# A token stage with attention and eight experts: factors and z worked out chunk by chunk inside attention, expert weights multiplied onto z

## The chip, the cores and the metric

The kernel runs on one core of a Trainium2 chip. The metric is the time of one execution on the device in microseconds (us). Before the change it is 1619.62 us, the median of three runs.

## The reference, cut to what matters

A Fourier operator turns an image batch into h of 64 x 64 x 64, which is joined with text tokens to 64 x 96 tokens of 64 features, 6144 in all. Then come an attention step and a mixture of experts:

```
def _L0_attn_ref(feats):
    f = _l2norm(feats.reshape(B * N, C))
    attn = softmax(f @ f.T, axis=-1)
    return _l2norm(f * 0.8 + (attn @ f) * (1.0 - 0.8))

def _L0_ffn_ref(x, Wg, bg, bias, W1, b1, W2, b2):
    x_flat = x.reshape(-1, D_MODEL)
    topk_vals, topk_idx = top_k(x_flat @ Wg + bg + bias, 2)
    topk_w = softmax(topk_vals, axis=-1)
    combine = (one_hot(topk_idx, NUM_EXPERTS) * topk_w[..., None]).sum(axis=1)
    h = relu(einsum('td,edh->teh', x_flat, W1) + b1)
    y = einsum('teh,ehd->ted', h, W2) + b2
    return einsum('ted,te->td', y, combine)

h = concatenate([tok_ref(x), txt], axis=1)
h = h + attn_ref(layernorm(h))
h = h + ffn_ref(layernorm(h))
```

Features 64, hidden width 128, 8 experts. All experts are computed for all tokens, and the combine weights (zero for six of the eight) select.

## The kernel before, in words

`operator_stage` (up to about 916 us) is the Fourier operator and is not touched. `token_stage` holds the tokens as 48 tiles of 128 (NT), in 6 chunks of 8 tiles (NC), and has one hand-written stream of instructions per engine; the order of the work is the order in these streams, and semaphores link them.

**Start.** SyncE (`block.sync`) loads the tokens and, after GpSimd's zeroing, 18 small loads (weights of gate and experts, biases, selection table `sel`), all on the semaphore `small`. VectorE centers and scales the tokens to f, TensorE turns them to `ft`, and VectorE prepares `unit`, `bgb`, `order` and `sel` before its first attention work.

**Attention.** The scores are symmetric. For chunk ci (columns) the program runs over the tiles of the later chunks and then its own (`TILES`, 168 tiles). Per tile: TensorE `scores` (L1381), ScalarE exponential in two halves (L1301), TensorE `mix` (L1397), which adds up the output of chunk ci. For a tile outside its own chunk VectorE also transposes the exponentials (`turned_exp`, L1095); after 8 of them (a group, 15 groups) TensorE runs the cross product `mix_across` (L1412) that gives chunk cj its share, and VectorE adds it to `acc` (`accumulated`). At the end of a chunk VectorE copies the output (`attended`, L1085), TensorE turns it (`turn`, L1422), and VectorE stores it to `att`. The first group of a next chunk is followed by `products` of the finished one: reductions for dot products.

**Handover.** After the last tile, `weights(EARLY)` works out from the dot products, for the first five chunks, the factors of the blend, of the residual and of the second layer norm (two square roots on ScalarE, L1278); `normalized(0)` makes z of chunk 0, TensorE turns it (`turn_z`, L1444), `gate` makes the logits (L1451), `weights(LATE)` handles the last chunk, `ranked(0)` picks the two best experts (L1164 to L1179), ScalarE `ratio` takes an exponential (L1327), `combined(0)` makes the weights, TensorE turns them (`turn_weights`, L1460) and ScalarE stores them (`rows_of_weights`).

**Expert loop.** 6 chunks x 8 experts. Per expert k:

```
up(k)        TensorE  hidden = W1 x turned z, two halves of 512 tokens    L1478
spread(k)    TensorE  weights of expert k over 128 rows, two matmuls      L1489
hidden(k)    ScalarE  relu(hidden + b1), two instructions                 L1334
weighted(k)  VectorE  hw = spread weights x relu, two instructions        L1215
down(k)      TensorE  y += W2 x hw                                        L1498
```

`down(k - 1)` stands after `spread(k)`. Between experts stands the work for the next chunk: `turn_z`, `gate`, `turn_weights`, `shift` (turn of the combine table, L1466), `shift_out` (second bias, L1471), and `turn_y` (L1505) for the chunk before; all of it uses PSUM bank 7 one after the other, ordered by the semaphore `side_free`. On VectorE stand `normalized`, `ranked`, `combined`, `grown` (adds the attention residual to the tokens), `shifted`, `collected` and `finished` between the multiplications.

Of the kernel before, what the change touches and what calls it, by code (L numbers as in the profile page):

```python
# [13 lines left out]
P = 128  # L14
# [52 lines left out]
def constant_table():  # L67
# [45 lines left out]
    for e in range(E):  # L113

        t[[e, E + e], T_SEL + P * e:T_SEL + P * (e + 1)] = 2.0 ** -10
# [764 lines left out]
def token_stage(nc, A, h_d, out):  # L880

    with ExitStack() as ctx:
# [10 lines left out]
        EARLY = slice(0, NT - 8)  # L893
        LATE = slice(NT - 8, NT)
# [9 lines left out]
        hw = late[:, 5120:7168].rearrange("p (k r n) -> p k r n", k=2, r=2)  # L904
        zz = late[:, 7168:8192].rearrange("p (k t d) -> p k t d", k=2, t=8)
# [12 lines left out]
        w2 = sb("w2", [P, E, D])  # L918
        wg2 = sb("wg2", [P, 2, E])
        b1 = sb("b1", [P, E])  # L920
# [27 lines left out]

        def across(n):

            return sum(TILES[m][1] // 8 != TILES[m][0] for m in range(n))

        def groups_of(ci):
# [5 lines left out]
        wt_mm, wt_ok, sel_ok = (sem(n) for n in ("wt_mm", "wt_ok", "sel_ok"))  # L959
        ct_mm, b_mm = sem("ct_mm"), sem("tb_mm")  # L960
        h_mm, h_ok, wb_mm, hw_ok, y_mm, y_ok, yt_mm = (sem(n) for n in (
            "th_mm", "th_ok", "wb_mm", "hw_ok", "ty_mm", "ty_ok", "yt_mm"))
        side_free = sem("side_free")
        o_ok, o_st = sem("o_ok"), sem("o_st")
        N_LD, N_SMALL = 4, 18

        def side_z(c):

            return 5 * c if c < 2 else 6 * c - 1

        def side_y(c):

            return min(10 + 6 * c, 35)
# [4 lines left out]
        def _(sp):  # L978
# [7 lines left out]
            for r in range(2):  # L986
                sp.dma_start(w1[64 * r:64 * r + 64, :, :], A["ew1"].rearrange("e c h -> c e h")).then_inc(small, 16)
                sp.dma_start(wg2[64 * r:64 * r + 64, r, :], A["wg"]).then_inc(small, 16)
                sp.dma_start(sel32[32 * r:32 * r + 32, :], A["table"][0:32, T_SEL:T_END]).then_inc(small, 16)
# [3 lines left out]
            sp.dma_start(b1[:, :], A["eb1"]).then_inc(small, 16)  # L993
# [21 lines left out]
        @block.gpsimd  # L1015
        def _(pool):
            g = nc.gpsimd
            g.memset(wg2[:, :, :], 0.0)
            g.memset(cwh[:, :, :, :], 0.0)
            g.memset(b2d[:, :, :], 0.0).then_inc(zeroed, 1)  # L1020
        @block.vector
        def _(dve):
# [47 lines left out]
            then(v.tensor_tensor(unit[:, 1, :], st[:, 4, :], st[:, 2, :], ALU.mult))  # L1070
            then(v.tensor_tensor(unit[:, 2, :], st[:, 6, :], st[:, 6, :], ALU.mult))
            then(v.tensor_tensor(unit[:, 2, :], unit[:, 2, :], unit[:, 0, :], ALU.mult))
            then(v.tensor_scalar(unit[:, 3, :], unit[:, 2, :], 0.64, None, ALU.mult))
            then(v.tensor_scalar(unit[:, 2, :], unit[:, 2, :], 0.8, None, ALU.mult))
            dve.wait_ge(small, 16 * N_SMALL)
            then(v.tensor_tensor(bgb[:, 0, :], bgb[:, 0, :], bgb[:, 1, :], ALU.add))
            for i in range(E):
                v.memset(order[:, i:i + 1], float(E - i))
            v.tensor_copy(idh[:, :], idt[:, :])
            v.tensor_copy(sel[:, :], sel32[:, :]).then_inc(sel_ok, 1)  # L1080

            def attended(ci):
                T = slice(8 * ci, 8 * ci + 8)
                dve.wait_ge(pv_mm, ENDS[ci] + 1)
                v.tensor_copy(ot[:, :], ps[:, 3, :]).then_inc(ot_ok, 1)  # L1085
                dve.wait_ge(ot_mm, ci + 1)
                v.tensor_copy(att[:, T, :].rearrange("p (h s) d -> p s h d", h=2),
                              ps[:, 7, :].rearrange("p (s h d) -> p s h d", s=4, h=2)).then_inc(att_ok, 1)
# [31 lines left out]
            def weights(T):  # L1120

                fa, aa = dots[:, 0, T], dots[:, 1, T]
                norm, inv_g, ff08, ff064 = (unit[:, i, T] for i in range(4))
                s, q, k, t = (st[:, i, T] for i in range(4))
                alpha, beta, grow_f, grow_a = (mixw[:, i, T] for i in range(4))
# [6 lines left out]
                then(v.tensor_tensor(t, fa, ff08, ALU.add))  # L1132
                dve.wait_ge(root_ok, n_root[0])
# [11 lines left out]
                then(v.tensor_tensor(alpha, grow_f, inv_g, ALU.add))  # L1145
                dve.wait_ge(root_ok, n_root[0])
# [4 lines left out]
            def normalized(c):  # L1151
                T = slice(8 * c, 8 * c + 8)
                if c >= 2:
                    dve.wait_ge(zt_mm, c - 1)
                v.tensor_tensor(zz[:, c % 2, :, :], f[:, T, :], wide(mixw[:, 0, T]), ALU.mult)
                part = tmp[:, 16 + 8 * (c % 2):24 + 8 * (c % 2), :]
                then(v.tensor_tensor(part, att[:, T, :], wide(mixw[:, 1, T]), ALU.mult))
                v.tensor_tensor(zz[:, c % 2, :, :], zz[:, c % 2, :, :], part, ALU.add).then_inc(z_ok, 1)  # L1158

            def ranked(c):  # L1160
# [7 lines left out]
                dve.wait_ge(side_free, side_z(c) + 2)  # L1168
# [53 lines left out]
            def finished(c):  # L1222
                T = slice(8 * c, 8 * c + 8)
                dve.wait_ge(yt_mm, c + 1)
                dve.wait_ge(side_free, side_y(c))
# [3 lines left out]
                dve.wait_ge(side_free, side_y(c) + 1)  # L1229
                dve.sem_inc(o_ok, 1)  # L1230

            for g in range(len(GROUPS)):
                ci, cj = GROUPS[g]
                for j in range(8):
                    turned_exp(g, j)
                if cj == ci + 1 and ci >= 1:
# [4 lines left out]
            products(NC - 2)  # L1241
            attended(NC - 1)
            weights(EARLY)
            normalized(0)
            products(NC - 1)
            weights(LATE)
            ranked(0)
            combined(0)
            for c in range(NC):
                for i in range(E):  # L1250
                    weighted(E * c + i)
                    if i == 0 and c >= 1:
                        collected(c - 1)
                    if i == 0 and c == 0:
                        grown(0)
                    if i == 1:
# [4 lines left out]
                        if c + 1 < NC:  # L1261
                            normalized(c + 1)
                    if i == 3 and c + 1 < NC:
                        ranked(c + 1)
                    if i == 4 and c + 1 < NC:
                        combined(c + 1)
                    if i == 6 and c + 1 < NC:
                        grown(c + 1)
# [6 lines left out]
        def _(act):  # L1275
# [18 lines left out]
            for n in range(len(TILES)):  # L1294
                for h in range(2):
                    act.wait_ge(s_mm, 2 * n + h + 1)
                    if n >= 6 and h == 0:
                        act.wait_ge(pv_mm, n - 5)
                        if across(n - 5):
                            act.wait_ge(te_ok, across(n - 5))  # L1300
# [300 lines left out]
```

## Time and profile before

| | us |
|---|---|
| median of 3 runs (lowest, highest) | 1619.62 (1617.04, 1621.36) |
| profiled execution, its own time | 1614.46 |
| its span, first to last instruction | 1612.6 |
| TensorE matmul busy | 1389.8 (86%) |
| VectorE busy | 1014.3 (63%) |
| ScalarE busy | 642.9 (40%) |
| attention's main loop | 954.2 to 1415.3 |
| handover | 1415.3 to 1440.9 |
| expert loop, to the last down | 1440.9 to 1606.8 |

PE is TensorE, DVE VectorE, ACT ScalarE, POOL GpSimd, SP SyncE; a q behind a name is its queue of DMA issues. Times of rows are counted from the first instruction of the profiled execution. A matmul in 32-bit floats shows as two instructions.

### The profile page before, as it was taken

What the parts mean: (1) busy time and instruction counts of PE and PEld (TensorE: products, weight loads), DVE (VectorE), ACT (ScalarE), POOL (GpSimd) and SP (SyncE); (2) the same over time, 40 slices, a digit from 0 to 9 for tenths busy, and PEclk for the clock granted to TensorE, in tenths of its full rate; (3) what the DMA queues carried; (4) which work ended last, traced back from release to release, by engine and by line L of the source; (5) the groups of instructions that cost most, each with busy time, mean ns of one, the idle gap of its engine ahead of it and who ended that gap; (6) DMA issues with size and microseconds to landing.
All of it is one profiled execution on the core that took longest, in us unless ns stands there. A gap on an engine that the chain in (4) does not pass through costs nothing. (4 is left out here: it accounts for less than half of the span.)

```text
span 1612.6 us, 45299 instructions
## 1 busy us (share of the span) xinstructions
PE 1389.8 (86%) x20052; PEld 557.5 (35%) x20052; DVE 1014.3 (63%) x1225; ACT 642.9 (40%) x867; POOL 278.8 (17%) x395
## 2 busy tenths in 40 slices
PE   3959989898898998987777269999999999958887
PEld 1614334243342433423422044343433433323232
DVE  2448888888878888875669263425435252367775
ACT  0215444454454443533535043434344344423433
POOL 3615325053160431502300000000000000000000
PEclk9969999999999999987879579999999999969999
DMA  5543646456365563644430311010010100000000
GB/s 87 151 91 104 167 105 190 106 145 167 101 179 124 137 170 91 172 120 110 120 46 9 74 34 26 2 28 1 2 27 2 28 1 1 1 1 7 7 14 13
DMA packets 112729, 119.42 MB, mean 74 GB/s; under 512 B 67844, under 2 KB 96740, under 8 KB 111256
## 3 DMA queue, kind: packets, MB, share of 16 engines
q1 hardware_dynamic: 97176, 78.76, 20.2%
q0 software_dynamic: 15360, 37.77, 8.7%
q8 instruction: 160, 2.62, 0.7%
q14 instruction: 33, 0.27, 0.1%
HBM read 75.44 MB, written 35.80 MB: 69 GB/s over the span
## 5 line engine op out<-in xcount | busy, mean ns | idle before, releaser
L432 ACT ACTIVATE r<-ps 128x2048 f32<-128x2048 f32 x128 | 240.4, 1878 | 298.1 <-PE ps L754 293.7
L553 DVE STREAM_TRANSPOSE rt<-r 128x2048 f32<-128x2048 f32 x128 | 291.4, 2278 | 4.1 <-ACT r L432 2.6
L1301 ACT ACTIVATE e<-ps_tok 128x512 f32<-128x512 f32 x336 | 182.4, 595 | 278.4 <-PE ps_tok L1381 278.4
L1381 PE MATMUL ps_tok<-ft 64*128 64x512 f32 x672 | 190.3, 641 | 0.9 <-DVE ft L1065 0.9
L1397 PE MATMUL ps_tok<-e,f 128*64 128x512 f32 x672 | 181.0, 617 | 0.2 <-ACT e L1301 0.2
L1095 DVE STREAM_TRANSPOSE turned_e<-e 128x1024 f32<-128x1024 f32 x120 | 145.1, 1232 | 55.4 <-ACT e L1301 55.4
L568 DVE STREAM_TRANSPOSE field<-ps 128x1024 f32<-128x1024 f32 x128 | 157.9, 1234 | 26.2 <-PE ps L743 25.0
L754 PE MATMUL ps<-field,tab 24*64 24x512 f32 x2048 | 152.5, 650 | 24.1 <-ACT r L432 19.3
L743 PE MATMUL ps<-zt,tab 48*64 48x192 f32 x2048 | 119.5, 351 | 29.4 <-DVE field L568 14.5
L782 PE MATMUL ps<-rt,gsel 128*32 128x512 f32 x1024 | 137.1, 658 | 4.6 <-DVE qacc L562 3.2
L371 POOL TENSOR_SCALAR wch<-wch,tab 128x384 f32<-128x384 f32 x96 | 120.7, 1258 | 72.9 <-DMA wch<-in_fwt 52.1
L363 POOL DMA_DIRECT2D wch<-in_fwt x96 | 57.1, 595 | 431.3 <-PE ps L709 431.1
L523 DVE STREAM_TRANSPOSE tt<-ps 128x512 f32<-128x512 f32 x192 | 123.8, 683 | 11.5 <-PE ps L629 9.9
L629 PE MATMUL ps<-r,tab 64*32 64x512 f32 x1536 | 106.4, 611 | 14.7 <-DVE qacc L562 14.7
L743 PEld LDWEIGHTS ps<-zt,tab 48*64 48x64 f32 x2048 | 73.2, 140 | 102.1 <-issue 48.8
L1412 PE MATMUL ps_tok<-turned_e,fi 32*64 32x256 f32 x3840 | 107.4, 376 | 0.0
L365 POOL DMA_DIRECT2D wch<-in_fwt x192 | 100.5, 528 | 4.9 <-issue 4.7
L709 PEld LDWEIGHTS ps<-spec,wch 64*64 64x64 f32 x4608 | 82.3, 136 | 54.0 <-issue 47.9
L1334 ACT ACTIVATE turned_e<-ps_tok,b 128x512 f32<-128x512 f32 x96 | 60.8, 684 | 91.9 <-PE ps_tok L1478 91.9
L1412 PEld LDWEIGHTS ps_tok<-turned_e,fi 32*64 32x64 f32 x3840 | 88.3, 131 | 24.5 <-issue 12.2
L1381 PEld LDWEIGHTS ps_tok<-ft 64*128 64x128 f32 x672 | 51.0, 184 | 130.5 <-ACT e L1301 119.1
L395 ACT COPY zc<-ps 128x384 f32<-128x384 f32 x96 | 46.0, 479 | 123.7 <-PE ps L709 123.7
(191 smaller groups left out, 1225.4 us busy)
## 6 DMA issues: line engine op xcount, KB each, us to landing
wch<-in_fwt POOLq DMA_DIRECT2D x96, 192.0 KB, 3.1
wch<-in_fwt POOLq DMA_DIRECT2D x192, 96.0 KB, 3.5
modes_scratch<-zo SPq DMA_DIRECT2D x96, 192.0 KB, 3.3
rs<-new_modes_scratch SPq DMA_DIRECT2D x72, 192.0 KB
new_modes_scratch<-rr SPq DMA_DIRECT2D x24, 432.0 KB
zt<-modes_scratch SPq DMA_DIRECT2D x16, 576.0 KB, 8.9
fi<-f SPq DMA_DIRECT2D x80, 64.0 KB, 2.0
zt<-modes_scratch SPq DMA_DIRECT2D x16, 288.0 KB
```

The source lines that it names most:

```text
L432: nc.scalar.activation(r[:, n % 2, :, :], ps[:, 0:4, :], ACT.Relu).then_inc(r_ok, 1)
L523: last = v.transpose(tt[:, slot, :, j, :, :].rearrange("p b o c -> p b (o c)"), ps[:, 6 + j, :].rearrange("p (xo n x) -> p n xo x", xo=8, ...
L553: v.transpose(rt[:, n % 3, :, :], r[:, n % 2, :, :]).then_inc(rt_ok, 1)
L568: v.transpose(field[:, n % 2, :, :, :, :].rearrange("p xo j n x -> p (j n) xo x"), ps[:, 4:6, :].rearrange("p j (n c) -> p (j n) c", c=32) ...
L743: last = mm(dst[:, :, :, 12 * ri:12 * ri + 12], ea[unit % 2][ri][rows, :], src, start=True, stop=True)
L754: last = mm(ps[64 * j:64 * j + 64, q, :].rearrange("p (xo n) -> p xo n", xo=8), db[rows, :], src, start=True, stop=True)
L782: last = mm(ps[32 * w:32 * w + 32, 6, :], gsel[:, 2 * l + g, :], src, start=(g == 0), stop=(g == 1))
L1095: v.transpose(turned_e[:, j, :], e[:, n % 6, :]).then_inc(te_ok, 1)
L1301: nc.scalar.activation(e[:, n % 6, 512 * h:512 * h + 512], ps[:, (2 * n + h) % 3, :], ACT.Exp).then_inc(exp_ok, 1)
L1381: mm(ps[:, (2 * n + h) % 3, :], ft[rows, j * P:j * P + P], ft[rows, i0:i0 + 512], start=True, stop=True).then_inc(s_mm, 1)
L1397: last = mm(ps[64 * h:64 * h + 64, 3, :], f[:, j, :], e[:, n % 6, 512 * h:512 * h + 512], start=(n == 0), stop=last_of)
L1412: last = mm(ps[out:out + 64, 4 + a, 0:256].rearrange("p (j r) -> p j r", r=32), fi[rows, ci % 2, b % 4, b // 4, :], turned_e[rows, :, 32 * ...
```

## The change

Six parts.

1. **Weights onto z.** Since a weight w is not negative, w x relu(a) = relu(w x a). `weighted(k)` now multiplies the spread weights with turned z into `zw` (one product of 128 x 512, four buffers), `up(k)` reads `zw`, `down(k)` reads the relu directly.
2. **Bias and last feature.** z has mean zero over its features, so feature 63 is minus the sum of the others: row 63 of W1 is subtracted from the other rows (`w1d`, `wgd`), row 63 of z is set to 1 and row 63 of `w1` holds the bias. `hidden(k)` is one relu over 1024 columns without a bias. For that four more small loads, w1 over 63 partitions, and the bias in elements of 4 bytes.
3. **One spread.** `sel` is block-diagonal over 64 rows: one matmul instead of two, in a bank of its own (4 + k % 2).
4. **Order of the loop.** `up(k + 1)`, `spread(k + 3)`, `down(k)`; the work between experts at other places (list `SIDE`).
5. **Factors inside attention.** `weights` is cut into `norms`, `spreads` and `factors`; with `products`, `grown` and `normalized` they are done for chunks 0 to 3 in the groups of the following chunks, where ScalarE takes the roots behind the second tile after a group. Those of chunks 4 and 5 (`LATE`) are done in the expert loop. z overwrites `att`.
6. **Chunk 0 ranked in attention.** In the last eight tiles (`TAIL`) TensorE turns z of chunk 0, makes its logits and turns its weights. VectorE's preparation of small tables, with its wait on `small`, moves behind the transposes of the first group.

```
-                rows = slice(32 * r, 32 * r + 16)
-                last = mm(ps[:, 4 + r, :], sel[rows, P * i:P * i + P], wth[rows, c % 2, :], start=True, stop=True)
+            mm(ps[:, 4 + k % 2, :], sel[:, P * i:P * i + P], wth[:, c % 2, :], start=True, stop=True).then_inc(wb_mm, 1)
...
         def weighted(k):
             dve.wait_ge(wb_mm, k + 1)
-            dve.wait_ge(h_ok, k + 1)
-            if k >= 2:
-                dve.wait_ge(y_mm, k - 1)
-            for r in range(2):
-                last = v.tensor_tensor(hw[:, k % 2, r, :], ps[:, 4 + r, :], hb[:, k % 2, r, :], ALU.mult)
-            last.then_inc(hw_ok, 1)
+            if k >= 4:
+                dve.wait_ge(h_mm, k - 3)
+            v.tensor_tensor(zw[:, k % 4, :], ps[:, 4 + k % 2, :], zt[:, k // E, :], ALU.mult).then_inc(zw_ok, 1)
...
-            for r in range(2):
-                last = nc.scalar.activation(hb[:, k % 2, r, :], ps[:, 2 * (k % 2) + r, :], ACT.Relu,
-                                            bias=b1[:, k % E:k % E + 1])
+            nc.scalar.activation(hb[:, k % 2, :, :], ps[:, bank:bank + 2, :], ACT.Relu).then_inc(h_ok, 1)
...
+            sp.dma_start(w1[rows, :, :], ew1[0:D - 1]).then_inc(small, 16)
+            sp.dma_start(w1[64 * r + D - 1:64 * r + D, :, :], A["eb1"].rearrange("h e -> e h")[None, :, :],
+                         allow_slow_non_contiguous=True).then_inc(small, 16)
+            sp.dma_start(w1d[rows, :, :], ew1[D - 1:D].broadcast_to([D - 1, E, HID])).then_inc(small, 16)
...
         for g in range(len(GROUPS)):
+            first, second = ci >= 1 and cj == ci + 1, ci >= 1 and cj == ci + 2
+            for j in range(4):
                 turned_exp(g, j)
+            if first:
+                products(ci - 1)
+                norms(T)
+            if second:
+                grown(ci - 1)
+                normalized(ci - 1)
+            for j in range(4, 8):
+                turned_exp(g, j)
+            if g == 0:
+                prepared()
+            if first:
+                spreads(T)
             accumulated(g)
+            if first:
+                factors(T)
...
+                if i == 4 and c == 0:
+                    products(NC - 1)
+                    norms(LATE)
+                if i == 7 and c == 0:
+                    spreads(LATE)
+                if i == 3 and c == 1:
+                    factors(LATE)
+                if i == 5 and NC - 2 <= c + 2 < NC:
+                    grown(c + 2)
+                    normalized(c + 2)
                 if i == 7 and c + 1 < NC:
                     shifted(c + 1)
...
+            if n == TAIL:
+                turn_z(0)
+            if n == TAIL + 2:
+                gate(0)
+            if n == TAIL + 6:
+                turn_weights(0)
+        turn_z(1)
+        spread(0)
+        spread(1)
         turn(NC - 1)
```

TensorE, from the last tiles of attention to the first experts. Before (`L1397` is the attention product, `L1422` the turn of its output, `L1444` the turn of z, `L1451` the logits, `L1460` the turn of weights, `L1478` up, `L1489` spread, `L1498` down):

```order
L1381 MATMUL ps_tok<-ft 128x512 x2
L1397 MATMUL ps_tok<-e,f 64x512 x4
L1422 MATMUL ps_tok<-idt,ot 128x128 x4
L1444 MATMUL ps_tok<-idt,turned_e 64x128 x8
L1451 MATMUL ps_tok<-wg,turned_e 128x16 x4
L1460 MATMUL ps_tok<-idh,cwh 32x128 x8
L1478 MATMUL ps_tok<-turned_e,w 128x512 x2
L1489 MATMUL ps_tok<-wth,sel 128x512 x2
L1466 MATMUL ps_tok<-idt,cw 64x128
L1478 MATMUL ps_tok<-turned_e,w 128x512 x2
L1489 MATMUL ps_tok<-wth,sel 128x512 x2
L1498 MATMUL ps_tok<-turned_e,w 64x512 x2
```

Of the change (`L1451` is now the attention product, `L1488` the turn of z, `L1495` the logits, `L1504` the turn of weights, `L1476` the turn of the output, `L1523` up, `L1532` spread, `L1540` down):

```order
L1488 MATMUL ps_tok<-idt,att 64x128 x8
...
L1495 MATMUL ps_tok<-wg,turned_e 128x16 x4
...
L1504 MATMUL ps_tok<-idh,cwh 32x128 x8
L1451 MATMUL ps_tok<-e,f 64x512 x2
L1488 MATMUL ps_tok<-idt,att 64x128 x8
L1532 MATMUL ps_tok<-wth,sel 128x512 x2
L1476 MATMUL ps_tok<-idt,ot 128x128 x4
L1523 MATMUL ps_tok<-turned_e,w 128x512 x2
L1532 MATMUL ps_tok<-wth,sel 128x512
L1523 MATMUL ps_tok<-turned_e,w 128x512 x2
L1532 MATMUL ps_tok<-wth,sel 128x512
L1540 MATMUL ps_tok<-turned_e,w 64x512 x2
```

Between the first three of these rows attention's scores and products go on. Turn of z, logits and turn of weights of chunk 0 have moved ahead of the last product, and a second up now stands between an up and its down.

VectorE, at the end of chunk 0 of the expert loop of the change (`L1240` is `weighted`, `L1158` to `L1169` are `spreads` of the last two chunks, `L1233` is `shifted`, `L1244` is `collected`):

```order
L1152 TENSOR_TENSOR st<-dots,unit 128x16
L1240 TENSOR_TENSOR turned_e<-ps_tok,turned_e 128x512 x3
L1158 TENSOR_SCALAR st<-st 128x16
L1159 RECIPROCAL st<-st 128x16
L1160 TENSOR_SCALAR mixw<-st 128x16
...
L1169 TENSOR_TENSOR mixw<-mixw,unit 128x16
L1233 TENSOR_TENSOR tok<-tok,ps_tok 128x512
L1244 COPY ot<-ps_tok 128x512
L1240 TENSOR_TENSOR turned_e<-ps_tok,turned_e 128x512
```

Twelve small operations stand there ahead of the addition of the shift; before the change they stood in the handover.

## Rows read from the trace of the kernel before

**Rows 1.** Busy time by stretch: length, then PE, PEld, DVE, ACT, POOL, clock, DMA share, GB/s
```profile
954.20:1415.30 461.10, 460.87 (x5220) 175.77 (x5220) 188.80 (x204) 182.66 (x338) 0.00 (x0) 1.00 0.05 13
1415.30:1440.90 25.60, 7.00 (x40) 5.26 (x40) 18.53 (x78) 4.22 (x8) 0.00 (x0) 0.59 0.00 0
1440.90:1450.10 9.20, 9.20 (x29) 2.43 (x27) 5.57 (x9) 3.46 (x7) 0.00 (x0) 0.65 0.01 2
1450.10:1606.80 156.70, 134.30 (x651) 44.54 (x649) 111.48 (x248) 64.25 (x112) 0.00 (x0) 1.00 0.02 9
```

**Rows 2.** Order of time, the handover: start, length, engine, line, out<-in, [idle before <-releaser]
```profile
1415.31 1.08 PE L1397 MATMUL ps_tok<-e,f 128*64 128x512 f32 x4 [0.16 <-ACT e L1301]
...
1425.91 2.85 PE L1444 MATMUL ps_tok<-idt,turned_e 128*64 128x128 f32 x16 [8.01 <-DVE turned_e L1158]
...
1433.61 0.23 DVE L1164 TENSOR_TENSOR lg<-ps_tok,bgb 128x64 f32<-128x64 f32 x1
...
1436.94 1.28 ACT L1327 ACT_TABLE_LOAD   x1 [3.95 <-DVE top L1179]
...
1440.93 2.08 PE L1478 MATMUL ps_tok<-turned_e,w 64*128 64x512 f32 x4
```

**Rows 3.** Order of time, the last experts of the last chunk
```profile
1600.56 1.13 PE L1478 MATMUL ps_tok<-turned_e,w 64*128 64x512 f32 x4
...
1601.63 0.39 PE L1489 MATMUL ps_tok<-wth,sel 16*128 16x512 f16 x2
1601.74 1.27 ACT L1334 ACTIVATE turned_e<-ps_tok,b 128x512 f32<-128x512 f32 x2 [1.55 <-PE ps_tok L1478]
...
1601.94 1.08 PE L1498 MATMUL ps_tok<-turned_e,w 128*64 128x512 f32 x4
...
1602.95 1.13 PE L1478 MATMUL ps_tok<-turned_e,w 64*128 64x512 f32 x4
1603.10 1.29 DVE L1215 TENSOR_TENSOR turned_e<-ps_tok,turned_e 128x512 f32<-128x512 f32 x2 [1.53 <-issue]
...
1604.44 0.39 PE L1489 MATMUL ps_tok<-wth,sel 16*128 16x512 f16 x2 [0.36 <-DVE turned_e L1215]
...
1606.83 1.08 PE L1498 MATMUL ps_tok<-turned_e,w 128*64 128x512 f32 x4 [0.99 <-DVE turned_e L1215]
```

**Rows 4.** Groups by line on TensorE, 1450.2 to 1606.7: five of each piece between experts
```profile
L1444 PE MATMUL ps_tok<-idt,turned_e 128*64 128x128 f32 x80 | 7.8, 277 | 4.0 <-DVE turned_e L1158 4.0
L1471 PE MATMUL ps_tok<-b2d,cwt 64*128 64x512 f32 x10 | 5.6, 641 | 0.9 <-ACT cwt L1322 0.9
L1451 PE MATMUL ps_tok<-wg,turned_e 128*128 128x16 f32 x40 | 5.3, 265 | 2.6 <-ACT turned_e L1282 2.6
L1505 PE MATMUL ps_tok<-idt,ot 128*128 128x128 f32 x20 | 3.3, 286 | 0.0
L1460 PE MATMUL ps_tok<-idh,cwh 128*32 128x128 f16 x40 | 2.0, 219 | 1.8 <-DVE cwh L1193 1.8
L1466 PE MATMUL ps_tok<-idt,cw 128*64 128x128 f32 x5 | 1.5, 298 | 2.5 <-ACT wth L1316 2.5
```

**Rows 5.** Order of time, the last group of attention (chunks 4 and 5)
```profile
1365.38 1.25 DVE L1095 STREAM_TRANSPOSE turned_e<-e 128x1024 f32<-128x1024 f32 x1 [0.82 <-ACT e L1301]
...
1373.66 1.25 DVE L1095 STREAM_TRANSPOSE turned_e<-e 128x1024 f32<-128x1024 f32 x1 [0.82 <-ACT e L1301]
...
1377.58 7.16 PE L1412 MATMUL ps_tok<-turned_e,fi 32*64 32x256 f32 x256
...
1377.78 0.68 DVE L1118 TENSOR_REDUCE dots<-tmp 128x8 f32<-128x512 f32 x1
```

**Rows 6.** Order of time, VectorE's first accumulation in attention
```profile
981.94 1.23 DVE L1103 COPY acc<-ps_tok 128x1024 f32<-128x1024 f32 x1 [9.95 <-PE ps_tok L1412]
```

**Rows 7.** DMA from 916 to 950 (packets, MB, share of 16 engines), and the last small load's issue
```profile
q1 hardware_dynamic: 3296, 2.72, 31.0%
...
927.21 0.43 SPq L995 DMA_DIRECT2D bgb<-in_bias  x1
```

More of the change, by code:

```diff
@@ L1069, in _ @@
             v.tensor_tensor(stack[:, :], idt[:, 0:D], idt[:, D:2 * D], ALU.add)
[L1070 to L1074, printed above, removed]
@@ new lines, in gate, with turn_weights @@
+            def gate(c):
+                side("gate", c)
+                for t in range(4):
+                    last = mm(ps[:, 7, 2 * E * t:2 * E * t + 2 * E], zt[:, c, P * t:P * t + P],
+                              wg2[:, :, :].rearrange("p r e -> p (r e)"), start=True, stop=True)
+                last.then_inc(lg_mm, 1)
+            def turn_weights(c):
+                side("rows", c)
+                pe.wait_ge(cw_ok, c + 1)
+                for t in range(8):
+                    r, s = t // 4, t % 4
+                    last = nc.tensor.transpose(ps[32 * r:32 * r + 32, 7, 64 * s:64 * s + 64].bitcast(F16), cwh[:, c % 2, t, :],
+                                               idh[:, :])
+                last.then_inc(wt_mm, 1)
@@ new lines, in shift, with shift_out, up @@
+            def shift(c):
+                side("turned", c)
+                nc.tensor.transpose(ps[0:64, 7, 0:P], cw[:, 8 * c:8 * c + 8, :].rearrange("p t e -> p (t e)"), idt[:, :]
+                                    ).then_inc(ct_mm, 1)
+            def shift_out(c):
+                side("shift", c)
+                mm(ps[:, 7, :], cwt[:, :], b2d[:, :, :].rearrange("p t d -> p (t d)"), start=True, stop=True).then_inc(b_mm, 1)
+            def up(k):
+                pe.wait_ge(zw_ok, k + 1)
+                if k >= 2:
+                    pe.wait_ge(h_ok, k - 1)
+                for r in range(2):
+                    rows = slice(64 * r, 64 * r + 64)
+                    last = mm(ps[:, 2 * (k % 2) + r, :], w1[rows, k % E, :], zw[rows, k % 4, :], start=True, stop=True)
+                last.then_inc(h_mm, 1)
@@ new lines, in spread, with down @@
+            def spread(k):
+                c, i = k // E, k % E
+                if i == 0:
+                    pe.wait_ge(side_free, freed("rows", c))
+                if k >= 2:
+                    pe.wait_ge(zw_ok, k - 1)
+                mm(ps[:, 4 + k % 2, :], sel[:, P * i:P * i + P], wth[:, c % 2, :], start=True, stop=True).then_inc(wb_mm, 1)
+            def down(k):
+                c, i = k // E, k % E
+                pe.wait_ge(h_ok, k + 1)
+                if i == 0 and c >= 1:
+                    pe.wait_ge(y_ok, c)
+                for r in range(2):
+                    last = mm(ps[64 * r:64 * r + 64, 6, :], w2[:, i, :], hb[:, k % 2, r, :], start=(i == 0), stop=(i == E - 1))
+                last.then_inc(y_mm, 1)
@@ L1422, in turn, with turn_y @@
+            def turn_y(c):
+                side("y", c)
+                pe.wait_ge(y_ok, c + 1)
+                for s in range(4):
                     last = nc.tensor.transpose(ps[:, 7, P * s:P * s + P], ot[:, P * s:P * s + P], idt[:, :])
-                last.then_inc(ot_mm, 1)
+                last.then_inc(yt_mm, 1)
             scores(0)
```

320 lines of the change are left out of this document (152 added, 168 removed).

## The prediction, made before the changed kernel ran

> **What bounds the kernel now.** I read the stages first, from a view that adds up each engine's busy time by stretch [rows 1]. Attention's main loop (954 to 1415 us) has TensorE busy for 460.87 of 461.10 us at a granted clock of 1.00: nothing can be gained there, and anything that holds TensorE up is lost. The handover (1415.3 to 1440.9) has it busy for 7.00 of 25.60 us at 0.59. The expert loop (1440.9 to 1606.8) has it busy for 143.5 of 165.9 us, with VectorE at 117 and ScalarE at 68. So there are 18.6 us idle in the handover and 22.4 us idle in the expert loop after 1450.1, and the rest there is TensorE work.
>
> Then the handover in order of time [rows 2]. It is a chain. The last attention product starts at 1415.31. VectorE works out the factors and z of chunk 0, and TensorE turns z only at 1425.91 and then takes the logits, VectorE ranks from 1433.61, ScalarE loads a table (1.28 us) at 1436.94 for one small exponential, the weights are turned, and the first expert starts at 1440.93. TensorE waited for nearly all of it, and its granted clock fell.
>
> Then two experts of the last chunk, where no other work is mixed in [rows 3]. On TensorE: "up" at 1600.56, "spread" at 1601.63, "down" at 1601.94, next "up" at 1602.95. That is 1.07 + 0.31 + 1.01 = 2.39 us. The next expert's spread stands at 1604.44 instead of 1604.02: it waits 0.36 us (by the row) for VectorE, whose two multiplications into hw take 1.29 us and can only begin when both ScalarE's relu (1.27 us) and the spread are done. That round (up, relu, multiply, down) is what the loop is held by besides TensorE.
>
> **The handover.** In the changed order, turning z of chunk 0, its logits and its weights stand between attention tiles, and so lengthen TensorE's attention work by their own time: 1.56 + 1.06 + 0.40 = 3.0 us [rows 4]. The last product then starts at 1418.3. After it come that product (1.0), turning z of chunk 1 (1.5), two spreads (0.5) and the turn of the last attention output (0.6, as the 3.3/5 of the like line in [rows 4]): the first up at 1421.9 instead of 1440.93, **19.0 us earlier**. VectorE's part (copy of the output and first multiplication, 512 columns each at 0.7) fits beside the turns. Ranking of chunk 0 (3.3 us, 1433.61 to the table load at 1436.94) runs beside four more attention tiles, and ScalarE's exponential there needs no table load, as it stands among exponentials.
>
> **The experts.** The weight now goes onto z: one product of 128x512 on VectorE (half of 1.29 us) instead of two, before "up" and no longer between relu and down. Up stands one expert ahead of down, and spread three ahead. Relu is one instruction over 1024 columns without a bias, at most the 1.27 us of the two; from the end of an up to its down there are now a down, an up and a spread, 2.3 us. So neither ScalarE (at most 1.3 + 0.2 of 2.3 us) nor VectorE is in the way, and TensorE's own 2.39 us per expert counts, with one change: spread is one matmul of 64 rows, not two of 16. No row shows that one. Half of the pair's 0.31 is 0.16 and the whole is the other bound; I take the middle, 0.24, so 2.32 us. 48 experts make 111.4 us; the first two spreads are counted above (-0.5), and the last down is not part of the sum to its start (-1.0): 109.9 us.
>
> At this place the Trainium skill, "TensorEngine Tiling (Array Packing)", Key Properties, says that a change of tiling mode drains TensorE. The old spread (16 rows) stood between two other shapes, the new one has the 64 rows of up. By that rule the spread would cost less than the middle, towards 0.16, and the time would be some 4 us less; the traces so far have no row for it.
>
> **The work between experts** is TensorE's too, and all of it stays [rows 4]: four turns of z at 1.56, five logits at 1.06, five turns of weights at 0.40, six of the combine table at 0.30, six shifts at 1.12, five turns of y at 0.66: 25.3 us. These are busy times, in which ends overlap the next start (1.08 busy for 1.01 between starts of a down in [rows 3]); some 31 pieces at 0.1 us give back 3: 22.3 us.
>
> **New waits.** Bank 7 of PSUM is used by these pieces in a fixed order, so a turn of z (expert 7 of a chunk) must wait until VectorE has added the shift. In chunks 1 to 3 VectorE has a multiplication ahead of that: it ends about 2.0 us after the expert's first up starts, the addition 0.7 us later, and TensorE is there after 2.32: 0.5 us each. In chunk 0, twelve small operations for the factors of chunks 4 and 5 stand ahead (0.24 us each, 18.53/78 in [rows 1]): 2.0 + 2.9 + 0.7 = 5.6 against 2.32, 3.3 us. Sum 4.8, I take 5.0 with bounds 0 and 15. The other lumps on VectorE are up to 5 us (products and norms of the last chunk; residual and z of chunks 4 and 5, seven operations of 512 columns at 0.7 as in [rows 5]; ranking 3.3): multiplications are issued three experts, nearly 7 us, ahead of the up that needs them, so TensorE is not held. ScalarE has four more table loads of 1.28 us in the loop; it has about 1 us per expert to spare and a relu that is needed one to two experts later, so I cost them at nothing. Were that cover gone, they would cost 5 us.
>
> **In attention.** Before, eight transposes of a group are followed by chunk products; now products (3.6 us, from 1374.9 to the end of the row at 1377.78) and norms (7 x 0.24) stand after the fourth. In the last group the transposes end at 1374.9 and the cross product starts at 1377.58 [rows 5]. With 5.3 us inserted after the fourth (it ends at 1366.6) and four left at 1.25 each: 1366.6 + 5.3 + 5.0 = 1376.9, 0.7 us before it is needed. The two roots on ScalarE need two table loads; they fall in the cross product of 7.16 us, in which no exponential can run. Root, twelve operations, root and two loads are 1.28 + 0.3 + 2.9 + 0.3 + 1.28 = 6.1 us. Both hidden, so zero, with the rest of the factors, residual and z of chunks 0 to 3 on a VectorE that was busy for 189 of 461 us.
>
> **The small loads** are 22 instead of 18, and VectorE now waits for them after its first eight transposes (which end at 981.94 - 9.95 = 972.0) and holds the first accumulation behind the wait, which is due at 981.94 [rows 6]. The bias becomes a row of w1, fetched in elements of 4 bytes: 2 x 1024 packets; w1 and its last row, two times each over 63 partitions, 2016 more of 512 bytes, 1024 of them new. Between 916 and 950 the queue moved 3296 packets in 31.0% of 16 x 34 us, 51 ns each [rows 7]. 4064 x 51 ns is 207 us for one engine, 13 us over sixteen. The last small load was issued at 927.6; four more at 0.6 us make it about 931. Spread over sixteen they land by 945: hidden.
> Here a rule speaks against the change. The Trainium skill, "DMA: Bandwidth & Descriptors", section on why a DMA increments its semaphore by 16, says that a DMA uses the largest number of engines up to 16 that divides the outermost sizes: 63 partitions give 9. By that the estimate is 23 us and landing near 955, hidden as well; if something leaves one engine, it is the rival below.
>
> **The sum.** First up 1421.9; experts 109.9, work between 22.3, waits 5.0: the last down starts at 1559.1 instead of 1606.83 [rows 3], and what follows it is as before. That is **47.7 us less**. Against the profiled execution (span 1612.6, its time 1614.46) it gives 1566.8; the median of the three runs is 1619.62, 5.2 us above it, and the forecast is set against the median: 1619.6 - 47.7 = **1572 us**.
>
> **Rivals.**
> (a) VectorE's lumps hold the experts after all: one late multiplication stops up, spread and down together. For it: the row that waits 0.36 us, and 22.4 us idle after 1450.1 now. Against it: the distance of three experts. If the idle time stayed at 22 instead of 5: 1572 + 17 = 1589.
> (b) The clock falls at the handover. Now it is 0.59 there and 0.65 for the 9.2 us behind it, where an up takes 2.08 us against 1.13 [rows 1, 2, 3]. The changed order leaves no idle stretch over about 1 us, so I doubt it. If some 9 us ran at half clock and then cost 6 more: 1578.
> (c) Attention is held: the 0.7 us of margin is missed by as much in the seven groups that get new VectorE work: +5, 1577.
> (d) **Slower**: the small loads run on one engine. Then they land at 931 + 207 = 1138 instead of before 982, and VectorE, with the accumulation and all transposes behind its wait, stops attention for 156 us: 1728. It decides the sign from a landing after 982 + 48 = 1030. For it: one-partition targets and 4-byte elements; against it: the 3296 packets of that stretch took 168 us of engine time inside 34 us, so loads over 64 and 128 partitions are spread.
> (e) The change does not shorten anything, since the loop is held by something that no row names: 1620.
>
> **How the numbers follow.** Forecast 0.58, (a) 0.20, (b) 0.08, (c) 0.08, (d) 0.04, (e) 0.02. Range: the spread's price gives 4 us either way, fewer waits 5 down, (a) the upper end: 1563 to 1590, which leaves out (d), (e) and tails. A measurement of this kernel can tell about 0.3% (5 us) from no change. Faster 0.94, same 0.02, slower 0.04.
>
> **What would show it.** Right: the first up within 1420 to 1424 and granted clock at 1.00 there; experts of the last chunk 2.3 us apart; full chunks about 23 us apart; an idle stretch of some 3 us before the turn of z at the end of chunk 0; cross products starting at the same times as before. Wrong: waits of TensorE for VectorE's multiplication in most chunks (a), ups of over 2 us (b), the end of attention later than 1419.5 (c), or VectorE idle near 975 to 1130 (d).

## The result, and the profile after

| | us |
|---|---|
| before, median of 4 | 1618.91 (1617.04 to 1621.36) |
| changed, median of 4 | 1563.57 (1557.57 to 1578.22) |
| ratio, 95% interval | 0.9671 [0.9600, 0.9742] |
| changed again, six runs beside eleven of before | 1566.56 against 1619.89, ratio 0.9685 [0.9658, 0.9713] |
| span of the profiled execution | 1558.2 (before 1612.6) |

The change is faster by 3.15% in the closer comparison, 51 us (46.5 to 55.4). The forecast was 1572 with 47.7 us gained.

First the stages of the changed kernel, busy time by stretch, with the columns of [rows 1]:

```profile
1370.77:1410.95 40.18, 40.18 (x410) 16.19 (x408) 13.85 (x47) 18.93 (x35) 0.00 (x0) 1.00 0.01 1
1410.95:1414.50 3.55, 3.55 (x31) 2.15 (x27) 1.44 (x3) 1.17 (x2) 0.00 (x0) 1.00 0.02 5
1414.50:1441.00 26.50, 23.93 (x104) 8.30 (x104) 22.88 (x70) 11.80 (x15) 0.00 (x0) 0.96 0.00 0
1441.00:1446.00 5.00, 5.00 (x21) 2.58 (x21) 0.50 (x1) 1.49 (x2) 0.00 (x0) 0.51 0.01 3
...
1414.50:1553.40 138.90, 134.17 (x613) 46.28 (x612) 82.27 (x223) 61.90 (x74) 0.00 (x0) 0.98 0.03 10
```

The first stretch begins with the fifteenth cross product, the second with the last product of attention, the third with the first up. TensorE is never idle at the handover and its clock stays at 1.00; where [rows 1] have 25.6 us with 7.0 busy, there are 3.55 us, all busy. In the expert loop (the last line, first up to the end of the last down) it is busy for 134.2 of 138.9 us; before it was 144.6 of 167.0 (the row below). So the loop got shorter by 17.7 us of waiting (22.4 to 4.7) and by 10.4 us of work. VectorE's busy time in it fell from 117 to 82 us. One stretch of 5 us runs at a granted clock of 0.51, which I had not foreseen in my forecast. The loop of the kernel before, between the same two ends:

```profile
1440.93:1607.91 166.98, 144.55 (x680) 47.16 (x678) 117.06 (x256) 67.71 (x118) 0.00 (x0) 0.98 0.02 9
```

The two profiled executions do not start attention at the same time, so I count from the fifteenth (last) cross product:

| from the last cross product | before | changed |
|---|---|---|
| first to last cross product | 402.91 | 402.97 |
| to the first up | 63.35 | 43.73 |
| first up to the end of the last down | 166.98 | 138.92 |
| from there to the end of the span | 4.69 | 4.78 |

The last three rows make 235.0 and 187.4 us: **47.6 us gained**. The first cross product also came 6.9 us earlier in this execution (967.80 against 974.67). Of that, 4.8 us lie ahead of the token stage (its first load was issued at 911.70 against 916.51), which the change does not touch; in the other profiled execution of the changed kernel (`e0_changed_again`) that load was issued at 917.50. So this start differs from one execution to the next and is no part of the gain. It also moves a sign that the prediction gave as a time: the first up stands at 1414.50, outside 1420 to 1424, but 6.9 us later, on the clock of the execution before, it is 1421.4.

The handover of the changed kernel in order of time, which answers to [rows 2] (L1488 turn of z, L1495 logits, L1504 turn of weights, L1451 attention's product, L1523 up):

```profile
1395.75 1.53 PE L1488 MATMUL ps_tok<-idt,att 128*64 128x128 f32 x16
...
1401.35 1.07 PE L1495 MATMUL ps_tok<-wg,turned_e 128*128 128x16 f32 x8
...
1402.45 0.23 DVE L1191 TENSOR_TENSOR lg<-ps_tok,bgb 128x64 f32<-128x64 f32 x1 [7.67 <-PE ps_tok L1495]
...
1406.54 0.21 ACT L1357 ACTIVATE top<-top 128x8 f32<-128x8 f32 x1
...
1410.61 0.41 PE L1504 MATMUL ps_tok<-idh,cwh 128*32 128x128 f16 x8
...
1410.95 1.08 PE L1451 MATMUL ps_tok<-e,f 128*64 128x512 f32 x4
...
1414.50 1.13 PE L1523 MATMUL ps_tok<-turned_e,w 64*128 64x512 f32 x4
```

The whole chain that TensorE used to wait for now runs beside attention's tiles. No table load stands ahead of the exponential (L1357), and the first up lasts 1.13 us where [rows 2] have 2.08.

Two experts of the last chunk, which answer to [rows 3] (L1532 spread, L1384 relu, L1540 down, L1240 multiplication):

```profile
1545.75 1.13 PE L1523 MATMUL ps_tok<-turned_e,w 64*128 64x512 f32 x4
...
1546.71 0.38 PE L1532 MATMUL ps_tok<-wth,sel 64*128 64x512 f16 x1
1546.92 1.02 ACT L1384 ACTIVATE turned_e<-ps_tok 128x1024 f32<-128x1024 f32 x1 [1.25 <-PE ps_tok L1523]
1547.02 1.08 PE L1540 MATMUL ps_tok<-turned_e,w 128*64 128x512 f32 x4
1547.12 0.69 DVE L1240 TENSOR_TENSOR turned_e<-ps_tok,turned_e 128x512 f32<-128x512 f32 x1 [0.99 <-PE ps_tok L1532]
1548.03 1.13 PE L1523 MATMUL ps_tok<-turned_e,w 64*128 64x512 f32 x4
```

Up to up is 2.28 us. No row of TensorE names a wait, while ScalarE and VectorE wait 1.25 and 0.99 us for it: the roles of [rows 3] are exchanged. The spread starts 0.96 us after the up (1.07 before) and the down 0.31 us after the spread, as before.

The place of the low clock, at the end of chunk 0 (L1169 is the last of the twelve factor operations, L1233 the addition of the shift):

```profile
1439.21 0.17 DVE L1169 TENSOR_TENSOR mixw<-mixw,unit 128x16 f32<-128x16 f32 x1
1439.41 0.69 DVE L1233 TENSOR_TENSOR tok<-tok,ps_tok 128x512 f32<-128x512 f32 x1
...
1440.15 2.88 PE L1488 MATMUL ps_tok<-idt,att 128*64 128x128 f32 x16 [2.57 <-DVE tok L1233]
1442.97 2.08 PE L1523 MATMUL ps_tok<-turned_e,w 64*128 64x512 f32 x4
...
1466.02 1.58 PE L1488 MATMUL ps_tok<-idt,att 128*64 128x128 f32 x16 [0.37 <-DVE tok L1233]
```

TensorE waits 2.57 us, and behind that wait the turn of z takes 2.88 us for 1.58 and the up 2.08 for 1.13: half the rate, the lower of its two clocks (1.2 GHz). In chunks 2 and 3 the same wait is 0.84 us and in chunk 1 0.37, with nothing behind it. These four waits, 4.6 us, are all that TensorE waits for in the loop.

### The profile page after: what moved, and what is told of

Its sections match the earlier page's. It is cut to its first block and busy times, and to the rows that moved or that the text cites. A ratio compares the mean times of both kernels' runs of the same rounds, so it can differ in the third digit from the quotient of the medians.

```text
span 1558.2 us, 45239 instructions
## 1 busy us (share of the span) xinstructions
PE 1370.7 (88%) x20004; PEld 553.0 (35%) x20004; DVE 992.7 (64%) x1251; ACT 646.4 (41%) x835; POOL 279.8 (18%) x397
## 5 line engine op out<-in xcount | busy, mean ns | idle before, releaser
L1451 PE MATMUL ps_tok<-e,f 128*64 128x512 f32 x672 | 181.0, 617 | 0.0
L569 DVE STREAM_TRANSPOSE field<-ps 128x1024 f32<-128x1024 f32 x128 | 157.9, 1233 | 26.5 <-PE ps L744 25.6
L710 PE MATMUL ps<-spec,wch 64*64 64x32 f32 x4608 | 87.5, 221 | 5.2 <-ACT r L433 2.0
```

Source lines behind the costliest of these rows:

```text
L569: v.transpose(field[:, n % 2, :, :, :, :].rearrange("p xo j n x -> p (j n) xo x"), ps[:, 4:6, :].rearrange("p j (n c) -> p (j n) c", c=32) ...
L710: last = mm(ps[64 * h:64 * h + 64, a, HB * k:HB * k + HB], wch[rows, c % 4, 64 * ky:64 * ky + 64], spec[rows, m, half, HB * ky:HB * ky + H ...
L1451: last = mm(ps[64 * h:64 * h + 64, 3, :], f[:, j, :], e[:, n % 6, 512 * h:512 * h + 512], start=(n == 0), stop=last_of)
```

## The experiments

All are compared from the first up to the end of the last down, unless another stretch is named: 138.92 us in the changed kernel. Each such figure comes from one profiled execution; an expectation that speaks of the time to the last down means its start, which is 1.1 us less (137.8).

### What repeats

> The changed kernel once more, to see what of its times repeats. Theory: everything behind the first cross product of attention repeats to 0.1 us (402.97 us from the first to the fifteenth cross product, 43.7 us from there to the first up, 137.9 us from the first up to the last down), and what differs between executions lies ahead of attention. The clock falls again behind the wait of 2.57 us at the end of chunk 0. Rival: the expert loop itself varies by some us, because the fall of the clock comes in some executions and not in others. Ratio to the kernel before: 0.965 to 0.972.

Measured: 403.00 us between the cross products, 43.79 to the first up, 138.97 for the loop, with the waits of 2.57, 0.37, 0.83 and 0.83 and the fall of the clock. What differs lies ahead of attention, as the theory said.

### The wait at the end of chunk 0 and the clock

`e1_spreads_behind`:

```
                     if i == 7 and c + 1 < NC:
                         shifted(c + 1)
+                    if i == 7 and c == 0:
+                        spreads(LATE)
```

(and the same two lines taken away above it).

> One edit: in chunk 0, expert 7, the twelve small factor operations stand behind the addition of the shift instead of ahead of it. Theory: the wait of 2.57 us ahead of the turn of z goes down to about 0.4, and the granted clock, which fell to 0.51 behind it, stays at 1.00, which gives another 2.7 us: from the first up to the last down 132.9 instead of 137.9 us. Rival: the fall of the clock at that place has nothing to do with the wait; then only the wait goes, 135.7 us, and a stretch at 0.5 remains.

Measured: 134.14 us (133.1 to the start of the last down), 4.78 less. The wait is 0.37 and the turn of z behind it is at full rate:

```profile
1438.61 1.58 PE L1488 MATMUL ps_tok<-idt,att 128*64 128x128 f32 x16 [0.37 <-DVE tok L1233]
```

2.20 us are the wait, and the other 2.58 us are what the clock had cost. As a whole time it is 1565.51 us, ratio 0.9677 [0.9637, 0.9717], which is not told from the changed kernel's 0.9685.

`e2_shift_first` moves the addition ahead of the multiplication in expert 7 of all chunks as well:

```
+                    if i == 7 and c + 1 < NC:
+                        shifted(c + 1)
                     if k + 3 < E * NC:
                         weighted(k + 3)
```

> As the run before, and the addition of the shift stands ahead of the multiplication in expert 7 of all chunks. Theory: all four waits of TensorE ahead of a turn of z (2.57, 0.37, 0.84, 0.84) go, first up to last down 130.5 us, 7.4 less than in the changed kernel. Rival: the waits only move, to the copy of y or to the multiplication that now comes later; then no better than 132.9.

Measured: 131.75 us (130.7 to the start of the last down). Two waits of 0.24 us are left. The loop of this kernel in one line:

```profile
1423.84:1555.60 131.76, 131.13 (x613) 44.98 (x612) 82.66 (x223) 61.83 (x74) 0.00 (x0) 1.00 0.03 11
```

TensorE is busy for 131.1 of 131.8 us at full clock; the waits did not move elsewhere. Its median is the lowest of the three, 1562.97 us, ratio 0.9649 [0.9621, 0.9676], against 1566.56 us and 0.9685 [0.9658, 0.9713] for the changed kernel. These intervals overlap, so as a whole time the gain over the changed kernel is not settled; in the trace the loop is 7.2 us shorter.

`e7_longer_waits` lengthens the waits of chunks 1 to 3:

```
+                    if i == 7 and 1 <= c < 4:
+                        for n in range(c):
+                            then(v.tensor_tensor(tmp[:, 0:8, :], f[:, 0:8, :], f[:, 0:8, :], ALU.mult))
```

> One, two and three idle multiplications of 128x512 are added on VectorE ahead of the addition of the shift in chunks 1, 2 and 3. Their outputs are not used. They lengthen TensorE's wait ahead of the turn of z to about 1.1, 2.3 and 3.1 us. Theory: the clock falls behind the waits of 2.3 and 3.1 us as it did behind 2.57, and each costs its own length and 2.7 us more; behind 1.1 us it does not. Rival: the fall in chunk 0 was not caused by the wait; then none of the three brings one, and each costs its length alone.

The turns of z at the ends of chunks 0 to 3:

```profile
1441.17 2.88 PE L1491 MATMUL ps_tok<-idt,att 128*64 128x128 f32 x16 [2.57 <-DVE tok L1233]
...
1467.77 1.58 PE L1491 MATMUL ps_tok<-idt,att 128*64 128x128 f32 x16 [1.09 <-DVE tok L1233]
...
1492.86 1.58 PE L1491 MATMUL ps_tok<-idt,att 128*64 128x128 f32 x16 [2.29 <-DVE tok L1233]
...
1518.68 2.88 PE L1491 MATMUL ps_tok<-idt,att 128*64 128x128 f32 x16 [3.01 <-DVE tok L1233]
```

Half right. Behind the added wait of 3.01 us the clock fell, at a place where the changed kernel waits 0.84 us and shows no fall, so a longer wait can bring it about; behind 2.29 us it did not, where the theory said it would. The loop took 144.81 us, 5.9 more: 4.3 of longer waits and 1.6 for the second fall, which was shorter than the first.

### One spread or two

`e3_two_spreads`:

```
-                mm(ps[:, 4 + k % 2, :], sel[:, P * i:P * i + P], wth[:, c % 2, :], ...)
+                for r in range(2):
+                    rows, cols = slice(32 * r, 32 * r + 16), P * i + 64 * r
+                    last = mm(ps[64 * r:64 * r + 64, 4 + k % 2, :], sel[rows, cols:cols + 64], wth[rows, c % 2, :], ...)
```

> The spread of the changed kernel as two matmuls of 16 rows, each into 64 of the 128 rows of the same bank, for the one of 64 rows. Theory (change of tiling drains): an up is followed by the spread after 1.07 us again instead of 0.97, and the spread takes no more than before (0.31 to the down): 48 x 0.1 = 4.8 us more from the first up to the end of the last down, 143.7 instead of 138.9 us. Rival (the spread costs its columns and nothing else): 138.9 us, the same within 0.5.

Measured: 141.35 us, 2.4 more, and that without a fall of the clock, though the wait in chunk 0 is the same:

```profile
1456.54 1.58 PE L1488 MATMUL ps_tok<-idt,att 128*64 128x128 f32 x16 [2.57 <-DVE tok L1233]
...
1537.83 0.40 PE L1534 MATMUL ps_tok<-wth,sel 16*64 16x512 f16 x2
1538.16 1.08 PE L1544 MATMUL ps_tok<-turned_e,w 128*64 128x512 f32 x4
```

The up ahead of these rows starts at 1536.77, so its spread follows after 1.06 us and the down after another 0.33: 2.40 us per expert against 2.28. Against the changed kernel without its fall (138.9 - 2.6 = 136.3) it is 5.0 us more, where the theory said 4.8; the forecast of 143.7 us missed because it counted on the fall. The Trainium skill, "TensorEngine Tiling (Array Packing)", Key Properties, states that a change of tiling mode drains TensorE; the 0.1 us per expert agree with it, but the same 0.1 us would come from any cost of a matmul of 16 rows behind one of 64.

### The handover in two halves

`e4_rank_behind` takes turn of z, logits, exponential and turn of weights of chunk 0 out of the tiles and puts them behind the last one, on TensorE as shown and on ScalarE likewise:

```
-                if n == TAIL:
...
-                    turn_z(0)
-                if n == TAIL + 2:
-                    gate(0)
-                if n == TAIL + 6:
-                    turn_weights(0)
...
+            turn_z(0)
+            gate(0)
+            turn_weights(0)
             turn_z(1)
             spread(0)
```

> The changed kernel with the turn of z, the logits, the exponential and the turn of weights of chunk 0 moved back behind the last tile of attention; factors, residual and z stay inside attention. Theory: from the fifteenth cross product to the first up 52 us at full clock (43.7 in the changed kernel, 63.4 before), and 55 to 57 if the waits of the chain (ranking 3.3 us and more) bring the clock down; so of the 19.6 us gained at the handover, 7 to 12 belong to ranking inside attention and the rest to the factors. Rival: most of the 19.6 us belongs to the factors and the clock, and this kernel keeps all but 3 us of it, 46 to 48 us.

Measured: 53.47 us from the last cross product to the first up, ratio 0.9789 [0.9735, 0.9844]. Its chain:

```profile
1409.48 1.06 PE L1492 MATMUL ps_tok<-wg,turned_e 128*128 128x16 f32 x8 [0.68 <-ACT turned_e L1330]
...
1416.01 0.62 PE L1501 MATMUL ps_tok<-idh,cwh 128*32 128x128 f16 x8 [5.46 <-DVE cwh L1220]
...
1417.30 2.88 PE L1485 MATMUL ps_tok<-idt,att 128*64 128x128 f32 x16 [0.67 <-ACT wth L1346]
...
1449.78 2.19 PE L1485 MATMUL ps_tok<-idt,att 128*64 128x128 f32 x16 [2.57 <-DVE tok L1233]
```

Within the wait of 5.46 us the granted clock fell to 0.50, and the turn of z behind it takes 2.88 us. So the 19.6 us are 9.9 for the factors inside attention and 9.7 for ranking there, clock included, a split inside the 7 to 12 of the theory; the rival would have had 46 to 48. The total was 1.5 us under the 55 to 57 that the theory gave with a fall of the clock. The last row is the wait of 2.57 us again: here the clock fell later and for a shorter time (2.19 us for the turn). The loop took 139.88 us, since its first ups still ran at the low clock (2.08 us each).

### How far ahead

`e5_two_ahead`:

```
-                    if k + 3 < E * NC:
-                        weighted(k + 3)
+                    if k + 2 < E * NC:
+                        weighted(k + 2)
```

and the spreads on TensorE likewise.

> Spread and multiplication two experts ahead of their down instead of three. Theory: the lumps on VectorE are no longer covered: about 1.9 us of waiting in each of five chunks (ranking), 2.6 for products and norms, 2.3 twice for residual and z, some 16 us, and 155 us (150 to 160) from the first up to the end of the last down instead of 138.9. Rival: two are enough, since VectorE is busy for only half of the loop: 139 to 141 us.

Measured: 158.64 us, 19.7 more. TensorE's ups now wait for VectorE's multiplication in every chunk, as in

```profile
1455.20 2.08 PE L1522 MATMUL ps_tok<-turned_e,w 64*128 64x512 f32 x4 [2.44 <-DVE turned_e L1240]
...
1475.25 1.81 PE L1522 MATMUL ps_tok<-turned_e,w 64*128 64x512 f32 x4 [1.68 <-DVE turned_e L1240]
...
1501.81 1.13 PE L1522 MATMUL ps_tok<-turned_e,w 64*128 64x512 f32 x4 [1.67 <-DVE turned_e L1240]
...
1517.20 1.13 PE L1522 MATMUL ps_tok<-turned_e,w 64*128 64x512 f32 x4 [1.72 <-DVE turned_e L1240]
```

Nine such waits make 14.7 us. With the waits for the shift TensorE is idle for 18.2 us in this loop (4.7 in the changed kernel), 13.5 of the 19.7. In the other 6.3 us matmuls are busy for 140.5 us instead of 134.2, mostly because the granted clock falls to 0.50 five times, for 3 to 4 us each. Two falls come with the waits of 2.44 and 2.56 us, three with waits of 1.68, 1.67 and 1.72 us; waits of 1.67, 1.72 and 1.67 us elsewhere in the same loop have none, as the last two rows show. The third expert of distance carries what VectorE does between its multiplications. The whole loop in one line:

```profile
1432.90:1591.54 158.64, 140.45 (x613) 47.53 (x612) 83.10 (x223) 62.50 (x74) 0.00 (x0) 0.95 0.03 9
```

`e6_before_up_ahead` is the kernel before with the up moved by one expert:

```
+            up(0)
             for c in range(NC):
                 for i in range(E):
                     k = E * c + i
-                    up(k)
+                    if k + 1 < E * NC:
+                        up(k + 1)
                     spread(k)
```

> The kernel before the change with one edit: up stands one expert further ahead; the weights are still multiplied onto the relu. Theory (the distance between steps matters, not where the weight is multiplied): relu is ready when the spread is, the round of up, relu, multiplication and down is broken, 150 to 156 us from the first up to the end of the last down instead of 167.0, held by VectorE, whose two multiplications and lumps are 22 of 28 us per chunk and now have a spread in a single buffer behind them. Rival (the multiplication must leave the way from relu to down): 163 us or more.

Measured: 155.2 us instead of 167.0, and as a whole time 1606.05, ratio 0.9924 [0.9890, 0.9959]. So 11.8 us of loop, against the 28.1 of the whole change, are had with no weights on z at all. TensorE's idle time in the loop went from 22.4 to 12.8 us (4.7 in the changed kernel), and what is left is mostly spent waiting for VectorE (the loop in one line, then the waits of one chunk):

```profile
1448.56:1603.74 155.18, 142.43 (x680) 47.07 (x678) 117.49 (x256) 68.55 (x118) 0.00 (x0) 0.98 0.03 9
...
1513.81 1.55 PE L1444 MATMUL ps_tok<-idt,turned_e 128*64 128x128 f32 x16 [0.65 <-DVE turned_e L1158]
...
1523.32 0.39 PE L1489 MATMUL ps_tok<-wth,sel 16*128 16x512 f16 x2 [1.13 <-DVE turned_e L1215]
...
1539.74 1.55 PE L1444 MATMUL ps_tok<-idt,turned_e 128*64 128x128 f32 x16 [0.65 <-DVE turned_e L1158]
```

A chunk lasts 25.93 us (1539.74 - 1513.81), against 28.20 before, 23.64 in the changed kernel (1489.67 to 1513.31) and 23.04 in `e2_shift_first`.

In one chunk of this kernel the clock fell behind waits of only 1.13 and 0.35 us, for between 3 and 4 us; the later chunks have the same two waits and no fall. The up behind them:

```profile
1471.95 1.95 PE L1478 MATMUL ps_tok<-turned_e,w 64*128 64x512 f32 x4
```

How the rest of the loop's gain divides is not shown. `e3_two_spreads` puts about 5 us on the single spread; the remainder, some 11 us if these parts simply add, belongs to the other edits together: the multiplication on z with half of VectorE's work, the third expert of distance (possible only with the weight on z, since the multiplication then needs no relu), the factors moved into attention, and a start at the full clock. No run takes the weights off z in the changed kernel.

### Relu in one or two instructions

`e8_two_relus`:

```
-                nc.scalar.activation(hb[:, k % 2, :, :], ps[:, bank:bank + 2, :], ACT.Relu).then_inc(h_ok, 1)
+                for r in range(2):
+                    last = nc.scalar.activation(hb[:, k % 2, r, :], ps[:, bank + r, :], ACT.Relu)
+                last.then_inc(h_ok, 1)
```

> The relu of the changed kernel as two instructions of 512 columns again (still without a bias). Theory: ScalarE is covered, the pair takes 1.27 instead of 1.02 us of the 2.3 us per expert and no TensorE wait appears: 138.9 us from the first up to the end of the last down, or 136.2 to 136.9 if the clock does not fall behind the wait of 2.57 us at the end of chunk 0. Rival: relu is on the way from up to down, and 0.25 us per expert come back: 145 us or more.

Measured: 138.99 us. The pair takes 1.09 us for 1.02, and only the very last down waits 0.18 us for it. The pair with a bias took 1.27 us before, so the bias and the second instruction were worth 0.18 and 0.07 us of ScalarE per expert, and neither shortened the loop, since ScalarE is covered. The rival, and the 1.27 us that the theory gave the pair, are refuted.

## Why the prediction was right, point by point

- **The handover**, 19.0 us forecast. Measured 19.6 (63.35 to 43.73). The first up was set by TensorE alone, as forecast, 3.55 us behind the last product (forecast 3.6). The three moved pieces are busy for 3.0 us but put the last product back by only 2.45 (40.18 us behind the cross product, 37.73 before), which is most of the 0.6 us gained beyond the forecast.
- **Attention costs nothing.** 402.97 against 402.91 us. In the last group the four late transposes ran back to back (1364.56, 4.63 us long) to 1369.2 and the cross product started at 1370.77, 1.6 us of margin where I had 0.7: the seven small operations of `norms` took 1.2 us and not 1.7, and the four transposes 4.6 and not 5.0. The roots' table loads fell into the cross product:

```profile
1370.96 1.28 ACT L1326 ACT_TABLE_LOAD   x1
1372.25 0.21 ACT L1326 ACTIVATE st<-st 128x8 f32<-128x8 f32 x1
...
1374.72 1.28 ACT L1366 ACT_TABLE_LOAD   x1
```

  Both are over at 1376.0, 2 us before the cross product ends. Rival (c) did not come.
- **The experts**, 2.32 us forecast, 2.28 measured. The term was mis-sized, and its form was wrong: the spread costs 0.31 us to the next start as before, and what got cheaper is the step from up to spread (0.96 for 1.07). Counted as a spread behind an up of 1.07 us it is 0.20 us, within the bounds of 0.16 and 0.31; 48 x 0.04 = 1.9 us.
- **The work between experts**, 22.3 us forecast. With the waits (4.6) and the clock (2.6) taken off, 130.6 us are left to the start of the last down; 48 experts at 2.28 less two spreads (0.6) and the last down (1.0) are 107.8, which leaves 22.8.
- **New waits**, 5.0 us forecast (3.3, and three of 0.5). Measured 2.57, 0.37, 0.84 and 0.84, 4.6 in all, at the four places named.
- **What I missed**: behind the longest of these waits the clock fell and cost 2.6 us (`e1_spreads_behind`). I had looked for rival (b) at the handover, where no idle stretch is left, and not at the wait that I had put down myself. Against the forecast the handover gave 0.6 us more, the experts 2.1 and the waits 0.4; the work between cost 0.5 more and the clock 2.6. These cancel. That the sum agrees to 0.1 us, 47.7 forecast and 47.6 measured, is luck: the mechanism was right, and each term was right to within 2.6 us.
- **The small loads** were forecast to be issued by 931 and land by 945 to 955. They were issued later:

```profile
915.38 6.32 SPq L998 DMA_DIRECT2D w1d<-in_ew  x1
...
937.81 0.43 SPq L1006 DMA_DIRECT2D bgb<-in_bias  x1
...
966.17 0.17 DVE L1090 TENSOR_TENSOR bgb<-bgb 128x8 f32<-128x8 f32 x1
966.37 1.22 DVE L1091 TENSOR_TENSOR w<-w,w1d 128x1024 f32<-128x1024 f32 x1
```

  The last issue came 26.1 us after the first token load (10.7 in the kernel before, from 916.51 to 927.21): issues of the new loads take up to 6.32 us of the queue, where I had 0.6. The last transfer ended by 942 us, 30 us behind the first token load, which is inside the forecast (28.5 to 38.5 behind it). The first operation behind VectorE's wait starts without idle time at 966.17, so rival (d) did not come, with some 24 us to spare. Whether a load over 63 partitions used nine of the DMA engines or sixteen was not measured.
- **The median.** 1572 was forecast by taking 47.7 from the median of before. The measured medians are 1563.6 and 1566.6. The part of attention, handover and loop accounts for 47.6 of the 51 us (46.5 to 55.4) by which the kernel got faster; the rest is within the interval, and I have no part of the change to put it down to.

## What to carry to other kernels

Where one engine is busy for 86% of a loop and others for less, look at the round that a single item takes through all engines and at how many items are under way: moving one matmul ahead by one item gave 11.8 us here without any new arithmetic, and one item less of distance cost 19.7. The lumps of work between the repeated steps of an in-order engine set how far ahead the others must be. A wait of TensorE is not always paid for with its own length alone: here the clock fell behind some waits of 1.1 to 3.0 us and cost up to 2.6 us more, so look behind the waits that you leave or make for matmuls that take twice their time. And test the parts of a change one by one: the part that stands first in this one was never taken out alone.

## What the runs showed of the hardware that I had not expected

- The same wait of 2.57 us at the same place had three outcomes: the clock fell and the next turn of z took 2.88 us (changed kernel, `e0_changed_again`, `e7_longer_waits`, `e8_two_relus`), it fell later and for a shorter time (2.19 us, `e4_rank_behind`), or it did not fall (1.58 us, `e3_two_spreads`). A wait of 2.29 us (`e7_longer_waits`) brought no fall, while three of 1.67 to 1.72 us did and three others of the same length did not (`e5_two_ahead`), and one fall came behind 1.13 and 0.35 us (`e6_before_up_ahead`). So the length of the idle stretch alone does not decide. What else does stays open: no run here varied where such a wait lies in time and nothing else.
- Issuing a load held SyncE's queue for very different times. The two loads of `w1d`, one row of W1 repeated over 63 partitions, took 6.32 and 4.26 us, and the two of the bias in elements of 4 bytes 0.77 and 2.24 us. A load of `w1` of the same size, also over 63 partitions, took 0.35 and 0.51 us (0.66 and 0.62 over 64 partitions before), so the count of partitions alone is not the cause. Nothing waited behind them here. Whether it is the repeated row or the many small elements issued just before was not tried.
